# An attention and LoRA mixture block on one Trainium2 core: first loads, halves of x passed on, two denominators and the closing laid otherwise

### What does this kernel compute?

```python
def attn(x, wq, wk, wv, wo):                      # H = 16, HD = 32
    xq, xk, xv = [(x @ w.T).reshape(b, s, H, HD) for w in (wq, wk, wv)]
    probs = softmax(einsum('bqhd,bkhd->bhqk', xq, xk))
    return einsum('bhqk,bkhd->bqhd', probs, xv).reshape(b, s, D) @ wo.T

def ffn(x, A, B, Wr, br):                         # E = 8, RANK = 64
    probs = softmax(x @ Wr.T + br)
    idx, weight = argmax(probs), max(probs)
    h = einsum('nd,erd->ner', x, A)
    y = einsum('ner,eor->neo', h, B) * (1.0 / RANK)
    return take(y, idx) * weight[:, None]

x = layernorm(x + attn(x, wq, wk, wv, wo))
x = layernorm(x + ffn(x, A, B, Wr, br))
```

### What was edited?

- The x of batch 0 is loaded in eight transfers of 256 KB, one for each 128 features of each half, each with a semaphore of its own. The second four are issued as the first four land. They were two transfers of 1024 KB.
- Two VectorE memsets of the stack tiles, which stood ahead of everything on that engine, now stand ahead of the low part of q/k tile 1 and right after it. The wait for all constants moves on VectorE, TensorE and GpSimd.
- `xi` passes on the rounded high part with a rounded identity, in one pass; VectorE then subtracts the bank from the plain values. The high parts of batch 1 are made two halves earlier.
- The denominators of slots whose number modulo 8 is 2 or 4 or 0 (asked at s of 1, 3 or 5 modulo 8) are made at half 6; at 1 and 3 it was half 3, and 11 in the last batch.
- The row maxima of slot 1, made in slot 0, are spread over three halves fewer.
- Two more of the last output products' first parts go from slot 31 into the closing, whose order changes. The last transposes of the experts now stand in the middle of the second last product `z`, and the last product takes its left operand from `split`, not from `hmT`.

```diff
-            PLAN[at + 7] = tiles("part", 0, 0, 6) if final else qks(batch + 1, 14, 2) + tiles("v", batch + 1, 0, 4)
+            PLAN[at + 7] = tiles("part", 0, 0, 4) if final else qks(batch + 1, 14, 2) + tiles("v", batch + 1, 0, 4)
...
-                X_HIGH[place - (batch == 1)] = X_LOW[place + 1] = batch, turn, kt
+                X_HIGH[place - 3 * (batch == 1)] = X_LOW[place + 1] = batch, turn, kt
...
-            until = MAXES * (s + 1) + min(MAXES, max(0, MAXES * (h + 1 - late) // (MAX_AT - late)))
+            until = MAXES * (s + 1) + min(MAXES, max(0, MAXES * (h + 1 - late) // (MAX_AT - 3 * (s == 0) - late)))
...
-        return 6 if s <= PAIRS or s % PAIRS == 5 else 11 if second(s) != second(s - 1) or s % PAIRS == 2 else 3
+        return 6 if s <= PAIRS or s % PAIRS in (1, 3, 5) else 11 if second(s) != second(s - 1) or s % PAIRS == 2 else 3
...
-    CLOSING = [("part", KB - 2), ("den", LAST), ("part", KB - 1)] + [("o", FIRST + t) for t in range(5)]
-    CLOSING += [("t1", FIRST), ("o", FIRST + 5), ("lg", FIRST), ("o", FIRST + 6), ("h", FIRST), ("t1", FIRST + 1), ("o", FIRST + 7)]
-    CLOSING += [("lg", FIRST + 1)]
-    for t in range(KB):
+    CLOSING = [("part", KB - 4), ("den", LAST), ("part", KB - 3), ("part", KB - 2)] + [("o", FIRST + t) for t in range(4)]
+    CLOSING += [("part", KB - 1), ("t1", FIRST), ("o", FIRST + 4), ("o", FIRST + 5), ("lg", FIRST), ("o", FIRST + 6), ("h", FIRST)]
+    CLOSING += [("t1", FIRST + 1), ("o", FIRST + 7), ("lg", FIRST + 1)]
+    for t in range(KB - 1):
         CLOSING.append(("t2", FIRST + t))
-        if t + 1 < KB:
-            CLOSING.append(("h", FIRST + t + 1))
+        CLOSING.append(("h", FIRST + t + 1))
         if t + 2 < KB:
             CLOSING.append(("t1", FIRST + t + 2))
-        CLOSING.append(("z", FIRST + t))
-        if t + 2 < KB:
+            CLOSING.append(("z", FIRST + t))
             CLOSING.append(("lg", FIRST + t + 2))
+    FINAL_T2, FINAL_Z = ("t2", FIRST + KB - 1), ("z", FIRST + KB - 2)
+    CLOSING += [FINAL_T2, FINAL_Z, ("z", FIRST + KB - 1)]
...
+        def hm_parts(n):
+            return split if n + 1 == KB * B else hmT
...
-            for c in range(2):
+            for m in range(2 * KT):
+                c, kt = divmod(m, KT)
                 if c:
-                    sp.wait_ge(x_loaded[0], 16)
-                sp.dma_start(x_half(0, c)[0][:, 1, :, :], xT_v[:, :, 512 * c:512 * c + 512]).then_inc(x_loaded[c], 16)
+                    sp.wait_ge(x_first[m - KT], 16)
+                sp.dma_start(x_half(0, c)[0][:, 1, kt, :], xT_v[:, kt, 512 * c:512 * c + 512]).then_inc(x_first[m], 16)
...
-                pe.wait_ge(x_loaded[c], 16 * (b + 1))
-                pe.matmul(bank[:, :], ident[:, :], x_half(b, c)[0][:, 1, kt, :], start=True, stop=True).then_inc(xi_ready, 1)
+                if c == 0 and kt == 0:
+                    pe.wait_ge(rounded_ident, 1)
+                pe.wait_ge(x_hi, 2 * KT * b + KT * c + kt + 1)
+                pe.matmul(bank[:, :], ident_r[:, :], x_half(b, c)[1][:, 0, kt, :], start=True, stop=True).then_inc(xi_ready, 1)
...
+                if piece == FINAL_T2:
+                    ahead = begin(FINAL_Z, True)
+                    for c in range(CHUNKS["z"] // 2):
+                        z(FINAL_Z[1], c, ahead)
+                if piece == FINAL_Z:
+                    for c in range(CHUNKS["z"] // 2, CHUNKS["z"]):
+                        z(n, c, ahead)
+                    continue
...
-                dve.wait_ge(x_hi, n + 1)
+                dve.wait_ge(x_loaded[c], 16 * b)
                 dve.wait_ge(xi_ready, n - 2 * KT + 1)
-                dve.tensor_tensor(rounded[:, 1, kt, :], BANK["xi", n][:, :], rounded[:, 0, kt, :].bitcast(f32), ALU.subtract).then_inc(x_lo, 1)
+                dve.tensor_tensor(rounded[:, 1, kt, :], plain[:, 1, kt, :], BANK["xi", n][:, :], ALU.subtract).then_inc(x_lo, 1)
...
-            dve.memset(stack0[3 * HD:KS, :, 0, :].bitcast(f32), 1.0).then_inc(const_ready, 1)
-            dve.memset(stack1[3 * HD:KS, :, 0, :].bitcast(f32), 1.0).then_inc(const_ready, 1)
...
-            dve.wait_ge(const_ready, CONSTS)
...
+            dve.memset(stack0[3 * HD:KS, :, 0, :].bitcast(f32), 1.0).then_inc(const_ready, 1)
             lo_part(1)
+            dve.memset(stack1[3 * HD:KS, :, 0, :].bitcast(f32), 1.0).then_inc(const_ready, 1)
+            dve.wait_ge(const_ready, CONSTS)
```

More of the change, by code:

```diff
@@ L319, in build_attention_lora_moe_block @@
         mrow = sb("mrow", [2 * KB, 2, 128], f32r)
-        ident, ones, rank = sb("ident", [128, 128]), sb("ones", [128, 32]), sb("rank", [128, E])
+        ident, ident_r, ones, rank = sb("ident", [128, 128]), sb("ident_r", [128, 128], f32r), sb("ones", [128, 32]), sb("rank", [128, E])
         mhalf, mone, eps_s, settle = sb("mhalf", [128, 2]), sb("mone", [128, 2]), sb("eps_s", [128, 2]), sb("settle", [128, 1])
@@ L331, in build_attention_lora_moe_block @@
         const_ready, ident_zero = sem("const_ready"), sem("ident_zero")
-        x_loaded, r_loaded = [sem(f"x_loaded{i}") for i in range(2)], sem("r_loaded")
+        x_first, x_loaded, r_loaded = [sem(f"x_first{i}") for i in range(2 * KT)], [sem(f"x_loaded{i}") for i in range(2)], sem("r_loaded")
         x_hi, xi_ready, x_lo = sem("x_hi"), sem("xi_ready"), sem("x_lo")
@@ L336, in build_attention_lora_moe_block @@
         wv_raw, wv_hi, wv_lo, wv_stored, wv_loaded = (sem(n) for n in ("wv_raw", "wv_hi", "wv_lo", "wv_stored", "wv_loaded"))
+        rounded_ident = sem("rounded_ident")
         tail_loaded, wo_loaded, wr_hi, wr_lo = sem("tail_loaded"), sem("wo_loaded"), sem("wr_hi"), sem("wr_lo")
@@ L574, in _ @@
             pool.memset(eps_s[:, :], EPS).then_inc(const_ready, 1)
-            pool.wait_ge(const_ready, CONSTS)
-            pool.wait_ge(x_loaded[1], 16)
+            pool.wait_ge(x_first[2 * KT - 1], 16)
             pool.dma_start(wide_f[:, 1, :, :], wvT.rearrange("(k p) n -> p k n", p=128)).then_inc(wv_raw, 16)
@@ L580, in _ @@
             pool.dma_start(br_s[:, :], br.to_broadcast([128, E])).then_inc(tail_loaded, 16)
+            pool.wait_ge(const_ready, CONSTS)
             def add(s, k):
@@ L792, in z @@
                     pe.wait_ge(b_loaded, 16)
-                done = one_of_three(bank[:, :], [hmT[:, i, at] for i in range(2)], [wb[:, i, kt, :] for i in range(2)], c)
+                done = one_of_three(bank[:, :], [hm_parts(n)[:, i, at] for i in range(2)], [wb[:, i, kt, :] for i in range(2)], c)
                 if c == PASSES * KT - 1:
@@ L827, in max_item @@
                     m = FIRST_MAXES[m]
+                if g == 0:
+                    pe.wait_ge(const_ready, CONSTS)
                 i, qb, c = m // (2 * KB), m // 2 % KB, m % 2
@@ L859, in out_block @@
                 done.then_inc(pv_done, 1)
-            pe.wait_ge(const_ready, CONSTS)
             early = iter(range(MAXES))
@@ L976, in x_high @@
                 plain, rounded = x_half(b, c)
-                act.wait_ge(x_loaded[c], 16 * (b + 1))
+                if b:
+                    act.wait_ge(x_loaded[c], 16 * b)
+                else:
+                    act.wait_ge(x_first[KT * c + kt], 16)
                 act.activation(rounded[:, 0, kt, :], plain[:, 1, kt, :], ACT.Copy).then_inc(x_hi, 1)
@@ L1037, in copy_hmT @@
                 act.wait_ge(t2_ready, n + 1)
-                if n:
+                if n + 1 == KB * B:
+                    for stored in qk_stored:
+                        act.wait_ge(stored, 16 * 8 * B)
+                elif n:
                     act.wait_ge(z_ready, n)
-                act.activation(hmT[:, 0, :], bank[:, :], ACT.Copy, scale=SCALING).then_inc(hmT_hi, 1)
+                act.activation(hm_parts(n)[:, 0, :], bank[:, :], ACT.Copy, scale=SCALING).then_inc(hmT_hi, 1)
             def softmax_sum(n):
@@ L1121, in _ @@
                 if half == WR_AT:
+                    act.activation(ident_r[:, :], ident[:, :], ACT.Copy).then_inc(rounded_ident, 1)
                     act.wait_ge(tail_loaded, 32)
@@ L1174, in x_low_passed @@
             def x_low_passed(b, c, kt):
-                n, rounded = 2 * KT * b + KT * c + kt, x_half(b, c)[1]
-                dve.wait_ge(x_hi, n + 1)
+                n, (plain, rounded) = 2 * KT * b + KT * c + kt, x_half(b, c)
+                dve.wait_ge(x_loaded[c], 16 * b)
                 dve.wait_ge(xi_ready, n - 2 * KT + 1)
-                dve.tensor_tensor(rounded[:, 1, kt, :], BANK["xi", n][:, :], rounded[:, 0, kt, :].bitcast(f32), ALU.subtract).then_inc(x_lo, 1)
+                dve.tensor_tensor(rounded[:, 1, kt, :], plain[:, 1, kt, :], BANK["xi", n][:, :], ALU.subtract).then_inc(x_lo, 1)
             def yT_low(n, bank):
@@ L1187, in hmT_low @@
                 dve.wait_ge(hmT_hi, n + 1)
-                dve.scalar_tensor_tensor(out=hmT[:, 1, :], in0=bank[:, :], scalar=SCALING, in1=hmT[:, 0, :].bitcast(f32),
```

(1 more changed line is left out.)

### What does the profiler show before the change?

One profiled execution on the slowest core, in us unless ns is written; L12 is line 12 of the kernel. 1 busy time (PEld: TensorE's weight loads), 2 busy tenths in 40 slices (PEclk: granted clock), 3 DMA queues, 4 the chain that ended last, 5 costly groups with the idle time before them and its releaser, 6 DMA issues.

```text
span 1504.5 us, 21331 instructions
## 1 busy us (share of the span) xinstructions
PE 1444.2 (96%) x7176; PEld 909.3 (60%) x7176; DVE 976.8 (65%) x1850; ACT 784.7 (52%) x1430; POOL 1143.6 (76%) x651
## 2 busy tenths in 40 slices
PE   7999999999999999999999999999999999999997
PEld 5745556666645666666555666666664565565376
DVE  6747666666566677665556667666556777775564
ACT  3455556655455456455555546545554555555332
POOL 0376879888887779887779888879777899999311
PEclk9999999999999999999999999999999999999999
DMA  7345736574443434345353435234464112220001
GB/s 225 99 139 149 229 95 190 162 218 120 148 169 105 128 100 120 99 148 192 95 185 106 141 106 147 66 106 142 132 162 156 39 44 60 65 51 23 22 1 57
DMA packets 93661, 178.37 MB, mean 119 GB/s; under 512 B 19680, under 2 KB 35056, under 8 KB 92656
## 3 DMA queue, kind: packets, MB, share of 16 engines
q1 hardware_dynamic: 70240, 133.46, 31.2%
q10 hardware_dynamic: 22976, 42.47, 8.2%
q0 software_dynamic: 336, 1.07, 0.3%
HBM read 119.30 MB, written 56.88 MB: 117 GB/s over the span
## 4 chain that ended last, share of the span: by engine, by line
PE 82%; DVE 7%; issue 5%; POOL 3%; DMA 2%; ACT 1%; SPq 1%; ACTq 0%; POOLq 0%; DVEq 0%
PE w L697 24%; PE pv L856 15%; PE sc L844 14%; PE mx L834 13%; PE w L741 6%; DVE mxc L1156 3%; PE mx L808 3%; POOL Psum L596 2%; PE mx L697 1%; PE mx L768 1%; PE w L749 1%; DMA qk_parts<-split 1%; PE sc L697 1%; PE mx L757 1%; DVE stats L1245 1%
## 5 line engine op out<-in xcount | busy, mean ns | idle before, releaser
L1156 DVE TENSOR_REDUCE mxc<-mx 128x1 f32<-128x512 f32 x1024 | 682.7, 686 | 399.3 <-PE mx L834 396.6
L1001 ACT ACTIVATE P<-sc 128x512 f32<-128x512 f32 x1024 | 602.1, 597 | 483.9 <-PE sc L844 461.9
L596 POOL TENSOR_TENSOR Psum<-Psum,P 128x1024 f32<-128x1024 f32 x286 | 674.2, 2386 | 26.6 <-ACT P L1001 24.9
L844 PE MATMUL sc<-stack 98*128 98x512 f32 x1024 | 461.8, 453 | 5.8 <-ACT P L1001 4.9
L834 PE MATMUL mx<-stack 96*128 96x512 f32 x1024 | 406.9, 402 | 11.6 <-DVE eq L1295 4.9
L844 PEld LDWEIGHTS sc<-stack 98*128 98x128 f32 x1024 | 193.6, 189 | 97.0 <-issue 36.2
L834 PEld LDWEIGHTS mx<-stack 96*128 96x128 f32 x1024 | 195.1, 191 | 89.9 <-issue 27.6
L856 PE MATMUL pv<-P,V 128*32 128x512 f32 x2048 | 249.0, 604 | 0.0
L593 POOL TENSOR_TENSOR Psum<-P 128x1024 f32<-128x1024 f32 x50 | 118.8, 2392 | 114.4 <-ACT P L1001 88.8
L697 PE MATMUL w<-xT_s,wqk_s 128*128 128x512 f32 x504 | 161.5, 412 | 10.8 <-DVE xT_s L1172 10.8
L856 PEld LDWEIGHTS pv<-P,V 128*32 128x32 f32 x2048 | 56.6, 110 | 128.0 <-issue 102.4
(11 more groups left out here) (172 smaller groups left out, 1270.1 us busy)
## 6 DMA issues: line engine op xcount, KB each, us to landing
stack<-qk_parts SPq DMA_DIRECT2D x186, 256.0 KB, 4.4
qk_parts<-split SPq DMA_DIRECT2D x56, 512.0 KB, 3.5
wqk_s<-wqk_parts SPq DMA_DIRECT2D x40, 512.0 KB, 4.1
den_s<-den_parts SPq DMA_DIRECT2D x124, 64.0 KB, 2.0
r_f<-x ACTq DMA_DIRECT2D x3, 2048.0 KB, 12.6
wide<-a_parts ACTq DMA_DIRECT2D x3, 2048.0 KB, 8.0
out<-r_f SPq DMA_DIRECT2D x12, 512.0 KB, 3.4
xT_s_f<-xT ACTq DMA_DIRECT2D x5, 1024.0 KB, 8.3
```

The lines of the kernel that those rows point to most:

```text
L596: pool.tensor_tensor(sums(s)[:, i, :], sums(s)[:, i, :], P[:, unit % NP, :], ALU.add).then_inc(add_done, 1)
L844: pe.matmul(sc[c][:, :], stack(s, i)[0:KS, 0, 128 * kb:128 * kb + 128], stack(s, i)[0:KS, 1, 512 * c:512 * c + 512], start=True, stop=True ...
L1001: act.activation(P[:, unit % NP, 512 * c:512 * c + 512], sc[c][:, :], ACT.Exp).then_inc(exp_done, 1)
L1156: dve.tensor_reduce(mxc[:, q % 2, at:at + 1], BANK["max", g][:, :], AX.X, ALU.max).then_inc(mx_done, 1)
```

### How long did it take before?

| | |
|---|---|
| time, median of 3 runs | 1507.79 us (1507.14 to 1510.0) |
| the profiled execution: its own time, its span | 1506.31 us, 1504.5 us |
| TensorE busy | 1444.2 us (96%) |
| VectorE, ScalarE, GpSimd busy | 976.8 us (65%), 784.7 us (52%), 1143.6 us (76%) |
| mean granted TensorE clock | 0.993 |
| share of TensorE in the chain that ended last | 82% |
| TensorE busy from 0 to 10.76 us; from 1480 to 1504.5 us | 0.00 us; 15.87 us |

### Faster or slower?

About level: a run takes 0.41% less time than it did.

The changed kernel takes 1502.01 us (median of 20 executions, 1498.87 to 1505.99) against 1507.89 us (20 executions, 1504.46 to 1514.69) for the kernel before: ratio 0.9959, 95% interval 0.9948 to 0.9971, so 5.9 us faster. The profiled execution took 1498.87 us, with a span of 1497.0 us.

What follows compares the result with a forecast made beforehand. TensorE was taken to bound the kernel nearly throughout (96% busy), so savings there count almost in full. Terms -3.4 - 5.5 - 4.5 - 3 - 1 + 2.9 + 0.5 = -14 gave 1493.8 us, range 1487 to 1500.5.

Steps and rivals of the forecast that it cites:

- The end: Last z product: its 1.98 us late start and slow 4.58 us run both go, about -3.4 us.
- The closing: Output products after slot 31: moved parts fill waits of 2.2 and 1.5 us and two smaller, about -5.5 us.
- Passing on x: Eight pairs of 1.02 us become single products, 5 us saved, less possible ScalarE stalls; counted -3 us.
- Denominators: Three TensorE waits for GpSimd's sums, 5.2 us in all, should vanish at half 6; counted -4.5 us.
- The opening: Start of the kernel: gives something back, +2.9 us and +0.5 us.
- the memsets: On VectorE between x and low parts, they move the first v product from 24.39 to near 27: +2.9 us.
- a late start: Small x transfers share the rings and may delay the first weights: +0.5 us.
- The maxima of slot 1: Row maxima of slot 1, made earlier: -1 us.

### Why the time fell by 6 us and not by 14

The cause of the gain is the closing. Put alone into the kernel before, it gave 1500.39 us against 1506.97 (ratio 0.9950), as much as the whole change (1502.0 against 1507.9, 0.9959). From the last slot's first score to the end the kernel took 126.6 us before and 118.6 us with it. The cause of the shortfall is that the other parts, forecast to bring 5 us net, brought nothing that the times show, above all the cheaper passing on of x: it was counted at 3 us, and with the old way put back the changed kernel was no slower (ratio 0.9938).

- **The end: right.** The prediction said that the last z product starts 2 us late and then runs at a fallen clock, and that both would go, 3.4 us. Its wait fell from 1.98 us to nothing and its twelve products from 4.58 to 3.04 us, 3.5 us.
- **The closing: right, a little generous.** Holes for the last normalisation and the first layer norm were to be filled by moved parts, 5.5 us. The wait of 2.2 us is gone, that of 1.5 us is 0.5 us, one of the two smaller ones (1.0 and 0.6 us) stayed at 0.8 us, and the granted clock of the last 120 us rose from 0.96 to 0.99. End and closing gave 8.0 us of the 8.9 us forecast; no run has one without the other.
- **Passing on x: wrong, the step that failed most.** It was put at -3 us, 5 us of work saved and some lost to ScalarE waiting for the transfer of x, on the ground that what TensorE no longer works on is saved almost in full. The work fell by 4.8 us (slot 3, in which x is passed on, without waits and slow clock: 37.9 to 33.0 us). But 2.6 us came back as waits and 1.7 us as slow clock, and slot 3 was 0.5 us shorter. ScalarE waited for no transfer. What held the stretch was a ring of VectorE and three PSUM banks. A quarter's low part stood in VectorE's queue behind the next half's row maximum, which needs a product that TensorE has yet to do; only then was the bank free. A product, the reduction and the low part, 0.50 + 0.69 + 0.68 us, make 1.87 us, and the maxima of that stretch started at 190.79, 192.67 and 194.55 us, every 1.88 us. Before, they had started every 1.88 us too (190.42, 192.30, 194.18): the ring set the pace already, and a cheaper product only lengthened the waits. TensorE waited 4.0 us for low parts instead of 1.7, and its clock fell for 3.4 us. With the low part made one half earlier, these waits were gone, slot 3 took 34.2 us instead of 39.2, and the kernel 1495.4 us (ratio 0.9920). With room of one more half between the passes and the order unchanged, slot 3 took 40.2 us, so it was the order and not the density. With the old passing on the changed kernel took 1500.6 us (0.9938), no more than with the new.
- **Denominators: right in kind, too high.** Three waits of 5.2 us were counted at 4.5 us. But the 5.2 us were those of one execution: they were 3.3 us in the trace of the kernel before with the new closing alone, whose program is the same up to slot 30, and 3.6 us with everything new but the denominators at their old halves. One wait of 0.9 us came up in slot 20. And the denominators had stood next to the attention products, both in 32 columns of the array; moved away, each slot pays 0.3 us more, also slots that never waited (44.84 to 45.18 us). Going back cost 1.5 us of slots and, in the traced execution, 1.7 us for a fall of the clock behind one of the waits; the median rose by 2.7 us (ratio 0.9977 against 0.9959, intervals overlapping). So the move gave some 1.5 to 3 us.

  The Trainium skill says, in TensorEngine Tiling (Array Packing), Key Properties, that changing the tiling mode drains the engine. The 0.34 us agree with that in kind; no run here separates the drain from other causes.
- **The opening: the sum right, its parts not.** It was put at +3.4 us, 2.9 for the memsets and 0.5 for a late start; slot 0 started 3.7 us later. The start was 1.3 us earlier, not later: the second weight transfer landed after 6.2 us instead of 7.3, now that the four x transfers beside it are issued one by one over 1.8 us. It took 5.6 to 6.2 us in all six traces with the small transfers, and 7.3 and 7.6 us in the two with the large ones. The memsets cost more than was said. They held up a q/k tile by 1.1 us and the first v product by 2.3 us, and after that idle time the clock fell, 1.6 us more over fifteen products. With the memsets back at the head slot 0 started at 54.7 us instead of 60.1, earlier than the 56.4 us of the kernel before, and the kernel took 1498.3 us (ratio 0.9940).
- **The maxima of slot 1: right in size or better, as far as shown.** Put at -1 us; no run has them alone. A wait of 1.6 us went from slot 0, one of 1.1 us for a transfer of the maxima came in slot 1. Slots 0 to 2 together took 2.8 us less, of which part is the clock, which fell twice there before and not after (the first time at the end of the wait of 1.6 us).
- **The clock, left out of the sum.** The prediction counted the falls of the clock that end and closing would lose, and none that new waits would bring. The loss by the clock, (1 - mean granted clock) x span, was 9.7 us with the new closing alone and 14.0 us with the whole change. With the old passing on it was 10.1 us, and with the low part earlier 10.5 us: both of these have the new opening, so the waits in the passing on, and not the opening, bring most of the 4 us. In the traces the clock stood at half for 3.4 to 10.2 us of slot 3 wherever those waits were 2.9 to 4.0 us, and never where they were 1.7 us or nothing. Why the clock falls behind one wait and not behind the same wait in another execution stays open.

Of the 8 us that were missing, the passing on accounts for 4 to 6 by estimate (forecast -3; by the old way put back, a loss of 1 by the medians, of 3 by the ratios, with overlapping intervals), the denominators for 2 to 3, end and closing for 1. These add up to 8 within the scatter of the times.

### What carries over to other kernels?

When a product that sits between two others in a short ring of PSUM banks gets cheaper, look at who frees the banks and in which order that engine does it: a release queued behind work that itself waits for the next product closes a loop in which the cheaper product no longer counts. Free a bank with the first instruction that can. Look at the spacing of the products ahead of the change: if it equals the time of such a loop, the engine that you make cheaper doesn't set it. Idle time at the head of an engine's program is the place for memsets; here, moved next to the data, they stood in its path. And a wait read from one trace is one sample: the same three waits were 5.2 us in one trace and 3.3 us in another.

### What did the runs show of the hardware?

The granted clock of TensorE falls to 0.5, 1.2 of 2.4 GHz, for 3.4 us or two or three times that, in a kernel that keeps TensorE 96% busy. In the eight traces this came 44 times while TensorE still had work, and each time close to the end of a wait of TensorE, from the last half us of it to 2.2 us behind it, the waits there being 0.85 to 2.5 us in all: in the changed kernel at 27.3 us behind 2.33 us, at 194.5 us behind 0.90, 0.91 and 0.66 us, at 959.1 us behind 0.85 us; with the denominators put back at 508.0 us, at the end of a wait of 1.63 us. But not each such wait is followed by a fall: the one of 0.85 us in slot 21 stands in all eight traces and the clock fell behind it in six, the one of 2.1 us in slot 26 stands in all and the clock fell in two. So the profiled span of one execution is good to some us only. Fifteen products with such a stretch among them took 5.30 us instead of 3.66.

With four transfers of 256 KB issued over 1.8 us, the weight transfer of 256 KB beside them landed after 5.6 to 6.2 us (six traces); beside one of 1024 KB it landed after 7.3 and 7.6 us (two traces).
